# First graph layer: x read back early and summed in place, statistics by VectorE, biases as matmuls, flag read early

### What is the reference?

```python
h = relu(layernorm(x))
x1 = x + segment_sum(h[src], dst, 3125) @ W0.T + b0          # first layer
h = relu(layernorm(x1))
h = tanh(h @ W_in + b_in)                                    # first state
for _ in range(12):                                          # time steps, dt = 0.5
    agg = segment_sum(h[src], dst, 3125) / max(degree, 1)
    diff = tanh(gelu(agg @ W1 + b1) @ W2 + b2)
    h = h + (diff - relu(clearance) * h) * dt
out = x1 + h
```

### Which lines change?

x is kept in DRAM as before, but is now read back once, into its own place in SBUF, while the last adjacency tile is built; the one-hot ring changes places so that this region is free. `residual` adds the product to it in place, for all chunks without a buffer in between. b0 and b_in come into PSUM as a matmul of a row of ones with the bias row, ahead of the product. Mean and variance come from VectorE (`bn_stats`, `bn_aggr`), the root from ScalarE; ScalarE goes through a chunk from root to tanh before the next. tanh reads PSUM directly. The flag is read into each engine's register within the first block, and the bounds of the steps are worked out by GpSimd. The hooks are placed anew.

```diff
         def dst_columns(k, g, lo, hi):
-            layer = pairs(dst_oh[k % 2][:, AT[i]:AT[i + 1]], WIDE[i])
+            layer = pairs(dst_oh[(k + 1) % 2][:, AT[i]:AT[i + 1]], WIDE[i])
...
+        def read_flag(eng, name):
+            eng.wait_ge(s_flagc, 1)
+            FLAG[name] = eng.value_load(overflow[0:1, 0:1], min_val=0, max_val=1 << 30)
...
                 sp.dma_start(x_dram[:, :], parts[:, 0:PW].bitcast(F32)).then_inc(s_xkept, 16)
+                sp.wait_ge(s_xkept, 16)
+                read_flag(sp, "sp")
+                sp.wait_ge(s_mused, (KT - 1) * J)
+                sp.dma_start(x1_all[:, 0:x_split], x_dram[:, 0:x_split]).then_inc(s_xback, 16)
+                sp.dma_start(x1_all[:, x_split:KT * D], x_dram[:, x_split:KT * D]).then_inc(s_xrest, 16)
...
+                bounds(pool.memset(bound[:, 0:1], 1.0))
+                for t in range(STEPS):
+                    bounds(pool.tensor_scalar(bound[:, t + 1:t + 2], bound[:, t:t + 1], stat[:, 0, 0:1], DT,
+                                              ALU.mult, ALU.add))
+                read_flag(pool, "pool")
...
                 def step_scales():
...
-                    for t in range(STEPS):
-                        steps(nc.vector.tensor_scalar(bound[:, t + 1:t + 2], bound[:, t:t + 1], stat[:, 0, 0:1], DT,
-                                                     ALU.mult, ALU.add))
-
+                    dve.wait_ge(s_bound, 5 + STEPS)
...
+                read_flag(dve, "dve")
...
-                pe.wait_ge(s_flagc, 1)
+                read_flag(pe, "pe")
...
-        def overflowed(eng):
-            return eng.If(eng.value_load(overflow[0:1, 0:1], min_val=0, max_val=1 << 30) > 0)
+        def overflowed(eng, name):
+            return eng.If(FLAG[name] > 0)
...
                 for c in range(NCH):
-                    wait(sp, u_add, c)
-                    sp.dma_start(x_buf[:, 0:nodes(c)], tiles_of(x_dram, c)).then_inc(u_xin, 16)
...
+                def bias(bank, row, c):
+                    nc.tensor.matmul(bank[:, 0:nodes(c)].rearrange("p (a d) -> p a d", d=D), one_row,
+                                     row[0:1, :].rearrange("p (o d) -> p o d", o=1).broadcast_to([1, SIZES[c], D]),
+                                     start=True, stop=True)
+
                 def product(c):
+                    wait(pe, u_x1, c)
+                    bias(Y, b0_row, c)
                     pe.wait_ge(u_sum, c + 1)
-                    wait(pe, u_x1, c)
                     for i in range(SIZES[c]):
                         last = nc.tensor.matmul(Y[:, i * D:(i + 1) * D], agg[:, i * P:(i + 1) * P], w0t,
-                                                start=True, stop=True)
+                                                start=False, stop=True, skip_group_check=True)
...
                 def input_product(c):
+                    wait(pe, u_st, c)
+                    bias(INB, b_in_row, c)
                     pe.wait_ge(u_lntc, c + 1)
-                    wait(pe, u_pre, c)
...
-                FIRST_HOOKS = {3: ((3, product, 0), (13, product, 1), (23, normed_to_features, 0)),
-                               4: ((2, input_product, 0), (4, product, 2), (12, normed_to_features, 1),
-                                   (15, input_product, 1), (18, product, 3)),
-                               5: ((2, normed_to_features, 2), (5, input_product, 2), (8, product, 4),
-                                   (18, normed_to_features, 3), (22, input_product, 3)),
-                               6: ((3, product, 5), (9, normed_to_features, 4), (13, input_product, 4))}
+                pe.wait_ge(s_onerow, 1)
+                FIRST_HOOKS = {3: ((2, product, 0), (9, product, 1), (23, normed_to_features, 0)),
+                               4: ((1, product, 2), (3, input_product, 0), (9, normed_to_features, 1),
+                                   (13, input_product, 1), (17, product, 3)),
+                               5: ((5, normed_to_features, 2), (9, input_product, 2), (22, normed_to_features, 3)),
+                               6: ((1, input_product, 3), (2, product, 4), (15, normed_to_features, 4),
+                                   (17, product, 5), (19, input_product, 4))}
...
-                            if k == 2:
-                                product(NCH - 1)
-                            if k == 4:
+                            if k == 7:
                                 normed_to_features(NCH - 2)
                             if k == 8:
+                                product(NCH - 1)
+                            if k == 11:
                                 input_product(NCH - 2)
...
                 for c in range(NCH):
-                    if c >= 1:
-                        features(c - 1)
-                    variance(c)
-                    if c >= 1:
-                        first_state(c - 1)
+                    root_of_variance(c)
                     normalize(c)
-                features(NCH - 1)
-                first_state(NCH - 1)
+                    features(c)
+                    first_state(c)
...
                 def residual(c):
-                    n = nodes(c)
+                    x1 = tiles_of(x1_all, c)
                     dve.wait_ge(u_y, c + 1)
-                    dve.wait_ge(u_xin, 16 * (c + 1))
-                    wait(dve, u_x1out, 16 * c)
-                    wait(dve, u_ln, c)
-                    nc.vector.tensor_tensor(x1_buf[:, 0:n], Y[:, 0:n], x_buf[:, 0:n], ALU.add).then_inc(u_add, 1)
-                    dve.wait_ge(u_add, c + 1)
-                    nc.vector.tensor_tensor(by_tile(x1_buf[:, 0:n], c), by_tile(x1_buf[:, 0:n], c), row_over(b0_row, c),
-                                            ALU.add).then_inc(u_x1, 1)
+                    dve.wait_ge(s_xback, 16)
+                    if c >= 3:
+                        dve.wait_ge(s_xrest, 16)
+                    nc.vector.tensor_tensor(x1, Y[:, 0:nodes(c)], x1, ALU.add).then_inc(u_x1, 1)
+                    if c + 1 <= EARLY_SUMS:
+                        summed(c + 1)
                     dve.wait_ge(u_x1, c + 1)
-                    link(nc.vector.tensor_reduce(stat[:, 0, 0:SIZES[c]], by_tile(x1_buf[:, 0:n], c), AX.X, ALU.add))
-                    nc.vector.tensor_scalar(stat[:, 1, 0:SIZES[c]], stat[:, 0, 0:SIZES[c]], -1.0 / D, None, ALU.mult)\
-                        .then_inc(u_mean, 1)
...
+                    for i in range(SIZES[c]):
+                        last = nc.vector.bn_stats(bn[:, i, :], x1[:, i * D:(i + 1) * D])
+                    link(last)
+                    for i in range(SIZES[c]):
+                        last = nc.vector.bn_aggr(mean_var[:, i, :], bn[:, i, :])
+                    link(last)
...
                 for c in range(NCH):
-                    if c > EARLY_SUMS:
-                        summed(c)
                     residual(c)
-                    if c < EARLY_SUMS:
-                        summed(c + 1)
-                    if c >= 1:
-                        add_bias(c - 1)
                     inverse_root(c)
...
                     if c >= 1:
                         first_halves(c - 1)
+                    if EARLY_SUMS < c + 1 < NCH:
+                        summed(c + 1)
```

More of the change, by code:

```diff
@@ L135, in graph_layers_kernel @@
         overflow = sb("overflow", [P, 1], I32)
+        bn = sb("bn", [P, 4, 6])
+        mean_var = sb("mean_var", [P, 4, 2])
+        norm = sb("norm", [P, 2, 2, 4])
         psum = ctx.enter_context(nc.psum_tensor("psum", [P, 8, CH], F32))
@@ L308, in graph_layers_kernel @@
         s_eye, s_w12 = sem("s_eye"), sem("s_w12")
-        s_wm, s_sc, s_wmout, s_wmall = sem("s_wm"), sem("s_sc"), sem("s_wmout"), sem("s_wmall")
+        s_wm, s_sc, s_bound, s_wmout, s_wmall = sem("s_wm"), sem("s_sc"), sem("s_bound"), sem("s_wmout"), sem("s_wmall")
         s_soh, s_doh, s_mused, s_bankfree = sem("s_soh"), sem("s_doh"), sem("s_mused"), sem("s_bankfree")
+        s_xback, s_xrest, s_onerow, g_xback = sem("s_xback"), sem("s_xrest"), sem("s_onerow"), sem("g_xback")
+        x1_all = parts[:, 0:PW].bitcast(F32)
+        x_split = K0[3] * D
+        FLAG = {}
+        def read_flag(eng, name):
+            eng.wait_ge(s_flagc, 1)
+            FLAG[name] = eng.value_load(overflow[0:1, 0:1], min_val=0, max_val=1 << 30)
         N_XLOADS = sum(len(p) for p in LOADS[:NCH])
@@ L420, in _ @@
                 pool.tensor_scalar(rank_out, rank1, P - 0.5, None, ALU.is_gt).then_inc(s_out, 1)
+                bounds = Chain(pool, s_bound)
+                pool.wait_ge(s_w, N_WLOADS * 16)
+                bounds(pool.tensor_scalar(decay[:, 1:2], decay[:, 0:1], 0.0, -1.0, ALU.max, ALU.mult))
+                bounds(pool.tensor_scalar(decay[:, 2:3], decay[:, 1:2], DT, 1.0, ALU.mult, ALU.add))
+                bounds(pool.tensor_scalar(stat[:, 0, 1:2], decay[:, 2:3], -1.0, None, ALU.mult))
+                bounds(pool.tensor_scalar(stat[:, 0, 0:1], decay[:, 2:3], stat[:, 0, 1:2], None, ALU.max))
```

(110 more changed lines are left out.)

### Where does the old version spend its time?

How to read it: one execution, slowest core, us unless ns; L and a number is a source line. 1 busy time by engine, 2 the same in 40 slices (tenths; PEclk the granted TensorE clock), 3 DMA queues, 4 the chain that set the end, 5 groups by cost and what they waited for, 6 DMA issues and landing times.

```text
span 1277.3 us, 20111 instructions
## 1 busy us (share of the span) xinstructions
PE 1201.8 (94%) x8498; PEld 701.5 (55%) x8498; DVE 826.3 (65%) x1400; ACT 338.0 (26%) x690; POOL 32.5 (3%) x31
## 2 busy tenths in 40 slices
PE   3679998589999999999999999999999999999997
PEld 2556664355555555555555555555555555555555
DVE  8999996544656556656566565655656556656556
ACT  5567773553111111111111111211112111111112
POOL 9000000000000000000000000000000000000000
PEclk9679998899999999999999999999999999999999
DMA  4000001210000000000000000000000000000100
GB/s 134 2 2 2 1 2 31 94 38 1 1 1 1 1 1 1 1 1 1 1 1 1 1 1 1 1 1 1 1 1 1 1 1 1 1 1 1 52 23 29
DMA packets 11230, 13.89 MB, mean 11 GB/s; under 512 B 1306, under 2 KB 9538, under 8 KB 10756
## 3 DMA queue, kind: packets, MB, share of 16 engines
q1 hardware_dynamic: 7744, 10.94, 2.6%
q10 hardware_dynamic: 3396, 1.65, 0.4%
HBM read 7.70 MB, written 4.89 MB: 10 GB/s over the span
## 4 chain that ended last, share of the span: by engine, by line
PE 71%; DVE 8%; ACT 2%; issue 1%; DMA 1%; SPq 0%; DVEq 0%
PE psum L959 55%; PE psum L1016 8%; PE psum L1026 7%; DVE work L1317 1%; DMA work<-x_scratch 1%; DVE work L1314 1%; DVE work L1345 1%; DVE work L1304 1%; DVE agg L1297 1%; DVE work L1324 1%; ACT work L1114 1%; DVE state L1347 1%; ACT work L1159 1%; PE psum L971 0%; DVE parts L1349 0%
## 5 line engine op out<-in xcount | busy, mean ns | idle before, releaser
L959 PE MATMUL psum<-adj,parts 128*128 128x512 f16 (+4 forms) x4361 | 849.3, 351 | 1.6 <-DVE parts L1260 1.5
L959 PEld LDWEIGHTS psum<-adj,parts 128*128 128x128 f16 x4361 | 423.6, 98 | 373.1 <-issue 3.8
L1159 ACT ACTIVATE work<-work 128x512 f32<-128x512 f32 (+2 forms) x85 | 49.2, 579 | 582.0 <-DVE work L1324 582.0
L1297 DVE TENSOR_TENSOR agg<-psum,rdeg 128x512 f32<-128x512 f32 (+3 forms) x85 | 52.4, 617 | 192.7 <-PE psum L959 191.4
L1154 ACT ACTIVATE work<-psum,b_col,gelu_scale 128x512 f32<-128x512 f32 (+2 forms) x170 | 113.9, 720 | 232.1 <-PE psum L1016 232.1
L1317 DVE SCALAR_TENSOR_TENSOR work<-work,mlp_scale 128x512 f16<-128x512 f32 (+2 forms) x170 | 117.1, 689 | 6.0
L1026 PEld LDWEIGHTS psum<-w_half,work 128*128 128x128 f16 x1800 | 107.3, 98 | 22.0 <-issue 7.1
L1026 PE MATMUL psum<-w_half,work 128*128 128x128 f16 x1800 | 114.9, 220 | 2.9 <-DVE work L1317 2.2
L1016 PE MATMUL psum<-work,w_half 128*128 128x512 f16 (+2 forms) x510 | 111.4, 355 | 2.2 <-DVE work L1304 1.4
L1314 DVE TENSOR_SCALAR work<-work,mlp_scale 128x512 f16<-128x512 f32 (+2 forms) x170 | 76.5, 450 | 48.1 <-PE psum L1026 38.9
L493 ACT ACTIVATE adj<-psum 128x448 f16<-128x448 f32 x175 | 91.8, 544 | 34.5 <-PE psum L725 33.8
(11 more groups left out here) (176 smaller groups left out, 638.0 us busy)
## 6 DMA issues: line engine op xcount, KB each, us to landing
x_scratch<-parts SPq DMA_DIRECT2D x1, 1600.0 KB, 5.2
parts<-x_scratch SPq DMA_DIRECT2D x1, 1600.0 KB, 8.0
rdeg<-rdeg_scratch SPq DMA_DIRECT2D x1, 1568.0 KB, 6.8
work<-x_scratch SPq DMA_DIRECT2D x4, 256.0 KB, 2.9
x_scratch<-work SPq DMA_DIRECT2D x4, 256.0 KB, 2.0
parts<-in_x ACTq DMA_DIRECT2D x3, 256.0 KB
parts<-in_x ACTq DMA_DIRECT2D x4, 192.0 KB
out<-parts SPq DMA_DIRECT2D x3, 256.0 KB
```

The lines of the kernel that those rows point to most:

```text
L959: last = nc.tensor.matmul(bank[:, 0:width(c)], parts[:, at:at + D], adj[:, k * NP + cols(c).start:k * NP + cols(c).stop], start=(k == 0 an ...
L1297: nc.vector.tensor_tensor(agg[:, 0:w], bank_of(NCH + n)[:, 0:w], rdeg[:, cols(c)], ALU.mult)\
```

### How long did it take before?

| what | value |
|---|---|
| measured, median of 3 | 1279.94 us |
| the profiled execution | 1279.46 us, span 1277.3 us |
| TensorE (PE) busy | 1201.8 us, 94% |
| VectorE (DVE) busy | 826.3 us, 65% |
| ScalarE (ACT) busy | 338.0 us, 26% |
| GpSimd (POOL) busy | 32.5 us, 3% |

### What did the forecast say?

TensorE was taken to bound the kernel. About 30 us to be won, less 12.5 us of bias matmuls and 8 us of remaining waits, gave 9.5 us gained: 1270.5 us, range 1264.5 to 1275.5.

### Did it help?

The kernel needs nearly the same time, 0.43% less.

The changed kernel took 1274.57 us, the median of six runs (1269.79 to 1277.48), against 1279.46 us of the kernel before beside it: a ratio of 0.9957, 95% interval 0.9937 to 0.9976. It is faster by 4.9 us, about half of the 9.5 us forecast. Its runs spread over 7.7 us, those of the kernel before over 1.8 us. The execution whose profile follows took 1275.70 us.

What follows compares the result with a forecast made beforehand.

Steps and rivals of the forecast that it cites:

- The waits: Adjacency build to first step: TensorE waits 25.4 us before; 8 us were expected after, from ScalarE's chain and the boundary.
- 7 us at five transposes: First layer: ScalarE's chain of some 9 us a chunk makes TensorE wait at about five transposes, 7 us in all.
- 1 us at the boundary: Where the flag's branch was: TensorE still waits 1 us; before the change it waited 4.8 us there.
- The price of a bias: Fourteen bias matmuls on TensorE: at most 1.00 us for four tiles, three quarters for three, at most 12.5 us.
- The clock: Slowed products and sums between adjacency build and first step: lost clock about 5 us, an estimate, counted as winnable.
- The rival that ends slower: Six later transposes: ScalarE's chain adds some 3 us wait each, clock drops; 18 against 9.5, about 1288 us; chance 0.04.

### Why the forecast had the direction right and the size too large

Forecast were 1270.5 us (1264.5 to 1275.5) against 1279.94 us; measured were 1274.57 us against 1279.46 us beside it, a gain of 4.9 us instead of 9.5 us. That it is just half is in part the luck of these six executions: timed twice more beside the kernel before, the same program gained 7.6 us (1272.2 against 1279.82 us) and 7.8 us (1272.35 against 1280.12 us).

**The main cause of the measured outcome.** The change takes waits of TensorE away and puts new work on TensorE in their place. With the fourteen bias matmuls left out the kernel took 1257.92 us, 21.9 us under the kernel before (1279.82 us) and 14.3 us under the changed kernel timed beside it (1272.2 us). So the change with no bias on either engine is worth 21.9 us, and the bias matmuls give 14.3 us of them back. They lie on the path: without them TensorE's waits between the adjacency build and the first step were 7.3 us, with them 7.4 us.

**The waits: the sum was right, its parts were not.** The forecast let 8 of 25.4 us of waits stay; 7.4 us stayed: 3.2 us at three transposes, 2.3 us at the block boundary, 1.9 us for the state halves of a chunk. It had expected 7 us at five transposes, for ScalarE's chunk-by-chunk chain, 1 us at the boundary, and nothing for the halves. That these errors cancel was luck.

**The price of a bias: too low, the first step that failed.** The forecast took a bias at no more than a product, 1.00 us for four tiles and three quarters of that for three, 12.5 us in all, and called that an upper bound. By the starts of the matmuls around it in the trace, a one-row bias costs 1.25 us for four tiles and 1.03 us for three, 16.2 us in all; by TensorE's busy time with and without them it is 16.1 us. About 0.4 us of each is not its columns: the weights of one row were loaded only at the end of the matmul ahead, and those of the next product only at the end of the bias. With the same biases as sums over 128 rows the loads ran ahead, a bias cost 0.85 us and 0.64 us, and the kernel took 1267.79 us, 4.4 us less. The Trainium skill, page "TensorE: Matmul & The Clock Gate", section "Step-by-step: what each phase is for", says that weight loads are pulled ahead of running matmuls, where row groups don't conflict or the background weight buffer is used, and that the number of rows does not change a load's time. This case's traces agree on the time, 0.18 us for a load of one row and 0.19 us for one of 128. For 128 rows they also agree that loads run ahead (0.21 us ahead of the matmul); for one row between loads of 128 they show none that does, and the 0.4 us go with that.

**The clock: the second step that failed.** The forecast put the time lost at half clock before the change at about 5 us and took all of it as won. Before the change work ran at a granted clock of 0.50, the 1.2 GHz level, at 206.7 to 210.3, 254.0 to 258.1 and 268.2 to 271.7 us, 11.2 us of work, of which half, 5.6 us, is lost. These rows of the kernel before show it (TensorE's busy time, then the granted clock, DMA share, GB/s):

```profile
206.00:208.00 2.00, 1.33 (x4) 0.50 0.20 35
...
256.00:258.00 2.00, 2.00 (x8) 0.50 0.00 0
...
270.00:272.00 2.00, 2.00 (x8) 0.57 0.11 41
```

So the size of the loss was right; that it would all go was assumed. In the changed kernel's first trace only the first of these places is left, but it lasts from about 205.4 to 215.6 us, with TensorE busy throughout after an idle gap of 2.3 us. That is 10.2 us of work at half clock against 11.2 us: next to nothing was won back there. Two further traces of the same program had 6.4 and 2.8 us of work at half clock, and stretches from the build to the first step of 97.6 and 96.4 us against 100.3 us. So how much of the clock is won differs from execution to execution, and in these three the time with it; the eighteen runs lay between 1269.67 and 1277.48 us. The Trainium skill, page "TensorE: Matmul & The Clock Gate", section "Part 1: The HAM clock gate (the "warmup" mystery)", says that the moment of the rise varies by half a microsecond between runs of one kernel, since the chip's watch does not start with the kernel. The three traces agree that it varies, but here by far more: the rise came 10.7, 3.0 and 2.8 us after the work began. In the kernel before and in the four variants it came after 2.6 to 4.8 us, so the first trace of the changed kernel is the odd one of eight. Whether the one-row bias right behind the boundary lengthens the first stretch is not shown: it stood there in the two short cases too, and with only that one over 128 rows five runs kept within 2.9 us, too few to tell from chance.

**The sum, put right for the first pair of traces.** 18.0 us of waits less, 16.1 us of bias matmuls more, 0.5 us of clock won (half of 11.2 less 10.2): 2.4 us, where the stretch shows 3.5 us. Most of the rest is TensorE's other work: with half-clock time counted as half it was busy 72.7 us in the stretch before (78.25 us, 11.2 us of it at half clock), and 71.7 us in the kernel without biases. Why that is 1.0 us less is not shown.

**The rival that ends slower did not come.** It was a ScalarE chain that makes TensorE wait 18 us. With the biases put back on VectorE, which lengthens each chunk's chain by two passes, the waits did rise to 16.4 us, and still the kernel took 1267.93 us, 4.3 us less than with the matmuls. So the rest of the change, with the biases left on VectorE, gains 11.9 us (1267.93 against 1279.82 us); which of its parts does that, the early reload, the sum in place, the statistics, the flag or the hooks, no run separates. Moving the biases to the engine that bounds the kernel cost more than it saved.

### What carries over to other kernels?

Work that was moved here to the bounding engine to shorten another engine's chain was paid in full, while half of the waits that went would have gone without the move (25.4 us became 16.4 us with the biases on VectorE): time the kernel with that work left out, and with it left where it was, before keeping the move. Price a matmul by the starts of its neighbours with and without it, not by its own duration, and look at whether its weight load starts ahead of it. After a gap on TensorE, read its clock from the rows, and in more than one execution: one program worked 10.2, 6.4 and 2.8 us at half clock in three.

### What did the runs show of the hardware?

- A matmul of one row between matmuls of 128 rows kept both weight loads from running ahead: the loads were idle 5.6 us before fourteen biases, against 0.3 us when the same columns were summed over 128 rows. Summing 128 times the 128th part of the bias was the cheaper way by 4.4 us.
- TensorE's clock stayed at 0.50 for 10.2 us of unbroken work in one execution and for some 3 us in two others of the same program. In one of these it fell again near 254.8 us, where TensorE had been at work since an idle gap of 0.49 us ended at 250.0 us.
